# Graph attention: turned one-hots built by VectorE from loaded rows of numbers instead of by TensorE transposes

## The edit

The receivers' numbers within their blocks are now also kept as rows in DRAM (`rel_tab`, bf16, one row of 128 per chunk), written in the stage before attention, where GpSimd's loads of the next chunk rows wait for that store. In attention SyncE loads the 15 rows of a group to all 128 partitions of `OHT` (bf16, now three buffers), and VectorE compares them in place with the partition's number: one tensor_scalar over 128 x 1920 bf16 per group. The 15 transposes and 4 copies of a group are gone, and so is the table `AD` with the 16 fp32 products at the stage's start. The receivers' terms are split in three bf16 pieces that add up to them; 12 small products pick the group's blocks from the pieces, and the spreading product is bf16 with 12 columns instead of fp32 with 4. VectorE adds the three pieces by one reduce, and the edge's term is added before the gather is waited for, the sender's after.

```diff
+        rel_tab = nc.dram_tensor("rel_tab", [NK, P], BF16).ap()
...
+            RELR = rows3[:, 0].bitcast(BF16)[:, 0:P]
...
+                            sp.wait_ge(s_rl, n + 1)
+                            sp.dma_start(rel_tab[n * P:(n + 1) * P], RELR).then_inc(s_rls, 16)
...
                 def chunk_rows(n):
                     pool.wait_ge(s_gi, n + 1)
                     if n >= 1:
-                        pool.wait_ge(s_gf, n)
+                        pool.wait_ge(s_rls, 16 * n)
...
+                    dve.tensor_scalar(first[:], psg[:, 1:2], -1.0, float(P), ALU.add, ALU.mult)
...
                     dve.tensor_copy(rowsf, rows3[:]).then_inc(s_gf, 1)
+                    dve.wait_ge(s_gf, n + 1)
+                    dve.tensor_scalar(RELR, rowsf[:, 1], first[:], P - 0.5, ALU.subtract, ALU.min
+                                      ).then_inc(s_rl, 1)
...
-            AD = sb("AD", [P, HEADS, NK], F32, at)
             SCR = sb("SCR", [R, 4, P], F32, at)
-            ADT = SCR[0:NB]
-            ADG = sb("ADG", [P, J, HEADS], F32, at)
+            ADT = sb("ADT", [NB, 3, HEADS, P], BF16, at)
+            ADG = sb("ADG", [P, J, 3, HEADS], BF16, at)
+            LP = sb("LP", [P, HEADS, J], F32, at)
...
-            OHT = sb("OHT", [P, J, P], F32, at)
+            OHT = sb("OHT", [P, 3, J, P], BF16, at)
...
-            OHF = OHT[:].rearrange("p j f -> p (j f)")[0:NB, 0:NK]
-            px_l = px[:, 0:R].rearrange("p (h j) -> p h j", h=HEADS)
+            pg = pt[:, 0, 0:3 * R]
+            px_l = px[:, 0:3 * R].rearrange("p (j s h) -> p h j s", s=3, h=HEADS)
...
+                def rows_of(g):
+                    row = rel_tab[g * J:(g + 1) * J].rearrange("j e -> (j e)").rearrange("(o f) -> o f", o=1)
+                    sp.dma_start(OHT[:, g % 3].rearrange("p j f -> p (j f)"), row.to_broadcast([P, J * P])
+                                 ).then_inc(s_rb[g % 3], 16)
+
+                for g in range(3):
+                    rows_of(g)
...
+                for g in range(3, N_GRP):
+                    sp.wait_ge(s_x, g + 1)
+                    rows_of(g)
...
                 def turned(g):
-                    act.wait_ge(s_x, g + 1)
-                    act.copy(ADG[:].rearrange("p j h -> p h j"), AD[:, :, bass.ds(g * J, J)])
-                    for n in range(NF):
-                        w = min(4, J - 4 * n)
-                        act.wait_ge(s_tr, g * NF + n + 1)
-                        if n == NF - 1:
-                            act.wait_ge(s_mk, g + 1)
-                            act.copy(KT[:], pk).then_inc(s_kc, 1)
-                        act.copy(OHT[:, 4 * n:4 * n + w, :].rearrange("p a b -> p (a b)"), pt[:, n % 2, 0:w * P]
-                                 ).then_inc(s_te, 1)
+                    act.wait_ge(s_x, g + 3)
+                    act.wait_ge(s_tr, g + 1)
+                    act.copy(ADG[:].rearrange("p j s h -> p (s h) j"), pg.rearrange("p (q j) -> p q j", j=J)
+                             ).then_inc(s_ag, 1)
+                    act.wait_ge(s_tk, g + 1)
+                    act.wait_ge(s_mk, g + 1)
+                    act.copy(KT[:], pk).then_inc(s_kc, 1)
 
                 for n in range(3):
                     act.copy(idx[:, n, :], SRC[:, n * J:(n + 1) * J]).then_inc(s_i, 1)
                 act.wait_ge(s_at, 1)
-                act.copy(ADT.rearrange("b h p -> b (h p)"), pt[0:NB, 0, :]).then_inc(s_ac, 1)
-                for n in range(HEADS * CQ):
-                    act.wait_ge(s_ad, n + 1)
-                    act.copy(AD[:, n // CQ, (n % CQ) * CW:(n % CQ + 1) * CW], pu[:, n % 2, 0:CW]).then_inc(s_ae, 1)
-                act.wait_ge(s_ae, HEADS * CQ)
+                act.copy(ADT[:, 0].rearrange("b h p -> b (h p)"), pt[0:NB, 0, :]).then_inc(s_ac, 1)
                 keys(0)
+                act.wait_ge(s_ad, 1)
+                act.copy(ADT[:, 1], SCR[0:NB]).then_inc(s_ac, 1)
                 turned(0)
...
-                def turn_one_hot(g, u, banks):
-                    for n in banks:
-                        if n == 0:
-                            pe.wait_ge(s_o, g + 1)
-                        pe.wait_ge(s_te, g * NF + n + 1)
-                        for j in range(4 * n, min(4 * n + 4, J)):
-                            mm = pe.transpose(pt[:, n % 2, (j % 4) * P:(j % 4 + 1) * P], OH[:, u % 4, j, :], ident[:])
-                        if n == NF - 1:
-                            hold(pe, s_kb, g + 1)
-                            mm = pe.transpose(pk, KB[:].rearrange("p h j -> p (h j)"), ident[:])
-                        mm.then_inc(s_tr, 1)
-
-                def spread(g, chunks):
+                def block_terms(g):
+                    for q in range(3 * HEADS):
+                        mm = pe.matmul(pg[:, q * J:(q + 1) * J], ADT[:, q // HEADS, q % HEADS, :],
+                                       OHB[0:NB, bass.ds(g * J, J)], start=True, stop=True)
+                    mm.then_inc(s_tr, 1)
+
+                def turn_keys(g):
+                    hold(pe, s_kb, g + 1)
+                    pe.transpose(pk, KB[:].rearrange("p h j -> p (h j)"), ident[:]).then_inc(s_tk, 1)
+
+                def spread(g, u, chunks):
 
                     if chunks[0] == 0:
                         pe.wait_ge(s_l, g + 1)
+                        pe.wait_ge(s_ag, g + 1)
+                        pe.wait_ge(s_ot, g + 1)
                     for j in chunks:
-                        if j % 4 == 0:
-                            pe.wait_ge(s_te, g * NF + j // 4 + 3)
-                        mm = pe.matmul(px_l[:, :, j], OHT[:, j, :], ADG[:, j, :], start=True, stop=True)
+                        mm = pe.matmul(px[:, j * 3 * HEADS:(j + 1) * 3 * HEADS], OHT[:, u % 3, j, :],
+                                       ADG[:, j].rearrange("p s h -> p (s h)"), start=True, stop=True)
                     if chunks[-1] == J - 1:
                         mm.then_inc(s_x, 1)
...
                     sums(g - 2, u - 2, (4,))
                     if left != 0:
-                        turn_one_hot(g + 1, u + 1, (0,))
+                        block_terms(g + 1)
 
                     hold(pe, s_cm, g + 1)
                     pe.matmul(pc[0:1, 0:R], CM[:, 0:1], ident[0:R, 0:R], start=True, stop=True)
                     pe.matmul(pc[0:1, R:2 * R], CM[:, P - 1:P], ident[0:R, 0:R],
                               start=True, stop=True).then_inc(s_row, 1)
                     if left != 0:
-                        turn_one_hot(g + 1, u + 1, range(1, NF))
+                        pe.wait_ge(s_kc, g + 1)
+                        turn_keys(g + 1)
...
+                def turned_one_hot(g, i, u):
+                    k = u % UN
+                    dve.wait_ge(s_rb[k % 3], 16 * ((UN // 3) * (i + u // UN) + k // 3 + 1))
+                    rows_ = OHT[:, k % 3].rearrange("p j f -> p (j f)")
+                    dve.tensor_scalar(rows_, rows_, coli[:], None, ALU.is_equal).then_inc(s_ot, 1)
...
                     messages(g - 1, u - 1)
+                    dve.wait_ge(s_x, g + 4)
+                    c.mark(dve.tensor_reduce(LP[:], px_l, AX.X, ALU.add))
                     blocks(g - 2, 8)
+                    c.join()
+                    c.mark(dve.tensor_tensor(LP[:], LP[:], AE[:, :, bass.ds(g * J, J)], ALU.add))
+                    sums(g - 2, u - 2, (8,))
 
                     if left == 0:
                         dve.wait_ge(s_g[u % 4], 16 * J * ((UN // 4) * i + u // 4) + 16 * END)
                     else:
                         dve.wait_ge(s_g[u % 4], 16 * J * ((UN // 4) * i + u // 4 + 1))
                     a_src = G[:, u % 4, :, C_HEAD:XW:HW].rearrange("p j h -> p h j")
-                    c.mark(dve.tensor_tensor(L[:], a_src, AE[:, :, bass.ds(g * J, J)], ALU.add))
-                    sums(g - 2, u - 2, (8,))
-                    dve.wait_ge(s_x, g + 2)
                     c.join()
-                    c.mark(dve.tensor_tensor(L[:], L[:], px_l, ALU.add))
+                    c.mark(dve.tensor_tensor(L[:], a_src, LP[:], ALU.add))
                     sums(g - 2, u - 2, (9,))
...
                     sums(g - 2, u - 2, (12,))
+                    if left != 0:
+                        turned_one_hot(g + 1, i, u + 1)
                     if left is None or left >= 2:
                         one_hot(g + 2, u + 2)
```

More of the change, by code:

```diff
@@ L1336, in product_and_norm @@
             s_bk = sem("q_bk", at)
+            s_rl = sem("q_rl", at)
+            s_rls = sem("q_rls", at)
             s_bs = [sem(f"q_bs{k}", at) for k in range(2)]
@@ L1396, in product_and_norm @@
             blk_row = sb("blk_row", [1, 2, P], I16, at)
+            first = sb("first", [P, 1], F32, at)
             AR = sb("AR", [P, 3, 8, P], F32R, at)
@@ L1479, in _ @@
                     sp.wait_ge(s_bs[k], 16 * ((KC - k + 1) // 2))
+                sp.wait_ge(s_rls, 16 * KC)
             @block.gpsimd
@@ L1991, in attention @@
             s_tr = sem("a_tr", at)
-            s_te = sem("a_te", at)
+            s_tk = sem("a_tk", at)
```

(42 more changed lines are left out.)

## The computation

```python
def gat(x, src, dst, edge_attr, W, W_edge, att_src, att_dst, att_edge, bias):
    ...
    x_l = (x @ W).reshape(N, H, C)                    # N = 6250, H = 4, C = 32
    a_src = jnp.einsum('nhc,hc->nh', x_l, att_src)
    a_dst = jnp.einsum('nhc,hc->nh', x_l, att_dst)    # the receivers' terms
    e = (attr_all @ W_edge).reshape(-1, H, C)
    a_edge = jnp.einsum('ehc,hc->eh', e, att_edge)
    logits = leaky_relu(a_src[src_all] + a_dst[dst_all] + a_edge, 0.2)
    m = segment_max(logits, dst_all)
    p = exp(logits - m[dst_all])
    alpha = p / segment_sum(p, dst_all)[dst_all]
    return segment_sum(alpha[:, :, None] * x_l[src_all], dst_all) + bias

h = relu(layernorm(x)); x = x + sage_block(h, edge_index, ...)
h = relu(layernorm(x)); x = x + gat(h, edge_index, edge_attr_16, ...)
```

## Where the time went without the edit

| | |
|---|---|
| time, median of 3 (lowest to highest) | 3612.53 us (3607.38 to 3613.9) |
| profiled execution, its own time | 3607.8 us |
| its span | 3606.0 us |
| TensorE / VectorE / ScalarE / GpSimd busy, share of the span | 82% / 72% / 35% / 54% |
| TensorE busy in 2600 to 3000 us (attention stage) | 305.35 of 400 us |
| VectorE, GpSimd busy there | 276.31, 303.02 us |
| granted TensorE clock there | 0.68 |

### Profiler output for the unedited kernel

The page is one execution under the profiler, slowest core; times in us unless marked ns, Lnnn a source line. Parts: engine busy times, 40 slices in busy tenths (PEclk is TensorE's granted clock), DMA queues, the critical chain, the costliest instruction groups (busy, mean ns, idle before and its releaser), DMA issues. The chain is left out here.

```text
span 3606.0 us, 67019 instructions
## 1 busy us (share of the span) xinstructions
PE 2941.2 (82%) x21816; PEld 2459.1 (68%) x21816; DVE 2610.6 (72%) x7447; ACT 1246.8 (35%) x2571; POOL 1935.0 (54%) x1971
## 2 busy tenths in 40 slices
PE   5799999999998899888777777777777777777774
PEld 5566666677876778677766667666676666766674
DVE  4789999996497644577666666666676666766667
ACT  4455555665454566522222222222222222221220
POOL 5430101152102233277777777777777777777773
PEclk9999999999999999866666666666666666666666
DMA  5233333464078798622222222222222222222225
GB/s 169 85 130 149 134 134 141 159 171 153 16 251 236 217 274 266 205 55 55 55 55 55 55 55 55 55 55 56 55 56 55 55 56 55 56 54 55 55 55 96
DMA packets 150466, 378.32 MB, mean 105 GB/s; under 512 B 39080, under 2 KB 87776, under 8 KB 141780
## 3 DMA queue, kind: packets, MB, share of 16 engines
q0 software_dynamic: 66640, 129.84, 17.9%
q1 hardware_dynamic: 42120, 217.23, 16.1%
q10 hardware_dynamic: 41372, 26.95, 2.6%
HBM read 255.78 MB, written 119.69 MB: 104 GB/s over the span
## 5 line engine op out<-in xcount | busy, mean ns | idle before, releaser
L2096 POOL DMA_INDIRECT G<-x_tab,idx x1611 | 1531.2, 950 | 490.7 <-issue 490.7
L2186 PE MATMUL pu<-MSG,OH 128*128 128x140 f32 x3282 | 628.6, 354 | 0.3 <-DVE ACC L2283 0.3
L2283 DVE TENSOR_TENSOR ACC<-pu,ACC 128x140 f32 x1641 | 485.1, 296 | 142.0 <-PE pu L2186 89.2
L2117 ACT COPY OHT<-pt 128x512 f32<-128x512 f32 (+1 forms) x432 | 236.6, 558 | 978.4 <-PE pt L2162 977.8
L942 PE MATMUL psR<-SPL,AE 128*128 128x384 bf16 x3038 | 568.8, 328 | 0.0
L2186 PEld LDWEIGHTS pu<-MSG,OH 128*128 128x128 f32 x3282 | 561.8, 247 | 3.7 <-DVE ACC L2283 1.2
L909 ACT CAST AE<-psA 128x784 bf16<-128x784 f32 x496 | 397.6, 813 | 319.3 <-PE psA L932 318.6
L2175 PE MATMUL px<-ADG,OHT 128*128 128x4 f32 x3240 | 465.1, 270 | 0.0
L2175 PEld LDWEIGHTS px<-ADG,OHT 128*128 128x128 f32 x3240 | 437.1, 212 | 10.4
L1024 DVE TENSOR_TENSOR OHL<-iol,LH 128x1024 bf16<-128x1024 bf16 (+1 forms) x496 | 395.6, 798 | 21.9 <-PE psA L932 18.7
L2208 PE MATMUL pc<-ident,L 128*60 128x128 f32 x108 | 42.2, 391 | 450.2 <-DVE L L2351 450.2
(11 more groups left out here) (421 smaller groups left out, 3911.3 us busy)
## 6 DMA issues: line engine op xcount, KB each, us to landing
a_tab<-AE SPq DMA_DIRECT2D x62, 1568.0 KB
AE<-a_tab SPq DMA_DIRECT2D x60, 800.0 KB, 6.3
AE<-a_tab SPq DMA_DIRECT2D x60, 768.0 KB, 7.7
G<-x_tab,idx POOLq DMA_INDIRECT x1611
at_in<-in_edge_attr SPq DMA_DIRECT2D x26, 250.0 KB
room<-in_edge_attr ACTq DMA_DIRECT2D x24, 250.0 KB
ae_t<-room ACTq DMA_DIRECT2D x13, 256.0 KB, 5.9
AE<-ae_t SPq DMA_DIRECT2D x1, 3328.0 KB, 11.9
```

What stands on the lines that cost most here:

```text
L2096: pool.indirect_dma_start(G[:, u % 4, j, :], None, x_tab, bass.IndirectOffsetOnAxis(ap=idx[:, u % 4, j:j + 1], axis=0)).then_inc(s_g[u % 4 ...
L2117: act.copy(OHT[:, 4 * n:4 * n + w, :].rearrange("p a b -> p (a b)"), pt[:, n % 2, 0:w * P]).then_inc(s_te, 1)
L2186: mm = pe.matmul(pu[:, k[0], k[1]:k[1] + MW], OH[:, u % 4, j, :], MSG[:, u % 2, j, :], start=True, stop=True)
L2283: dve.tensor_tensor(a, pu[:, k[0], k[1]:k[1] + MW][:, None, :], a, ALU.add).then_inc(s_c, 1)
```

## On the chip

Change in run time: +0.73%.

The changed kernel took 3634.48 us (median of 9 runs, 3624.8 to 3643.17) against 3609.08 us of the kernel before, run beside it (10 runs, 3599.01 to 3616.07): ratio 1.0073, 95% interval 1.0056 to 1.009, so 20 to 32 us slower. The profiled execution took 3630.75 us, its span is 3628.9 us.

The account below looks back on a forecast made before the run. It took GpSimd's issue of gathers in attention as the bound: 3612 us, minus 1 for a shorter tail, plus 36 for gathers held by the new compare, about 3647; it predicted 3645 us, range 3611 to 3690.

Parts of the forecast that it names:

- What bounds the stage: Attention: GpSimd's issue of 1,356 gathers, 950 ns each with 413.2 us between, sets the pace; TensorE and ScalarE savings are off the path.
- forecast 1 to 2: Attention, VectorE: new compare, reduce and addition take 1 to 2 us a group and fit into its 3.5 us wait.
- The main cause: Attention: the new bf16 SBUF-to-SBUF compare, once a group, holds GpSimd's gather issue, adding 32 to 43 us over 107 groups.
- one of 0.94 us for one in which VectorE pauses: Kernel before: a gather's issue took 4.47 us under back-to-back bf16 SBUF instructions, the next 0.94 with VectorE pausing.
- The rival that the prediction named: Attention: compare falls where a gather isn't held, or is too short to hold; about 3611 us; within 0.2% had chance 0.2.
- The size of the hold: Attention: compare at most 1.1 us, partly in time GpSimd doesn't need; 0.3 to 0.4 us of hold a group, 36 us taken.
- The stage before attention: Stage before attention: its stores, like attention's loads to 128 partitions, cost the end nothing.
- saved behind the last gather (forecast: 1): Attention's tail: logits after the last gather are shorter by one small addition, about 1 us less.
- The forecast of 35 us more: Whole kernel: 3612 us, less 1 for the tail, plus 36 of hold, about 3647 us.

## Looking back

### Why the prediction was right in its cause and too high in its size

**What bounds the stage: right.** The prediction said that GpSimd's issue of gathers sets the pace of attention, and that work taken from TensorE and ScalarE is off the path. TensorE's busy time fell from 2941.2 to 2435.0 us, and the gathers, without a wait in either kernel, did not come faster. VectorE had 3.5 us a group to spare and has 3.1 with the compare added (its work grew by 0.8 us a group, forecast 1 to 2).

**The main cause: right, and shown.** The change made the kernel 0.73% slower (1.0056 to 1.009), about 26 us, and most of it is the new compare, a tensor_scalar over 128 x 1920 bf16 with its tensors in SBUF, that holds GpSimd while it issues a gather. With the compare written as a tensor_tensor with its fixed operand in PSUM, and everything else of the change left in, the compare took 2.14 us instead of 0.72, no gather under it was held, the time from the first gather to the last fell from 2038.0 to 2016.3 us (2021.8 before the change) and the kernel took 1.0011 (0.9996 to 1.0026) of the kernel before. With nothing but such a compare (1760 columns, read by nobody) put into the kernel before, the same length rose from 2021.8 to 2055.1 us and the kernel took 1.0083 (1.0067 to 1.01). A slower instruction made a faster kernel, because it is another engine that sets the end. That the operand counts, and not only the kind of instruction, is shown by a pair of fp32 scans of 0.41 us that all these kernels have. Over the eight traces, begun 0.05 to 0.19 us ahead of a gather, the one with both inputs in SBUF lengthened it in 268 cases of 268, the one with an input in PSUM in none of 12.

The prediction had read from the kernel before that a gather is held while such an instruction runs, and took one of 0.94 us for one in which VectorE pauses. That reading was too strong. VectorE paused for the first 0.29 us of that gather only and then ran this, with two inputs in SBUF, without any hold (5 such cases of 5 in that stage):

```profile
747.79 0.69 DVE L1024 TENSOR_TENSOR OHL<-iol,LH 128x1024 bf16<-128x1024 bf16 x1 [0.33 <-PE psA L932]
```

The gather began at 747.50 and ended at 748.44. The rival that the prediction named, a compare in a part of the gather that isn't held, so has a real mechanism; it didn't come true, since in 98 of 108 groups the changed kernel's compare reached 0.2 to 0.6 us into a gather that began under it, where it holds.

The Trainium skill, "SBUF — State Buffer", section "Who interferes with whom", says that VectorE in its two-port modes and GpSimd share a pair of SBUF ports by an exclusive lock, that tensor_scalar can enter such a mode, and that an instruction with at most one SBUF input outside these modes doesn't contend; the two runs above agree. The same page of the Trainium skill gives "blocked until DVE-end + ~115 ns" for a transfer under a tensor_copy (section "A bandwidth-pool intuition that's wrong (but worth ruling out)"). Where the compare was moved 2.15 us later, the held gather ended 0.12 us behind it, which agrees; where the compare ended early in a gather, the gather ended 0.82 us behind it, so the figure isn't the whole story. The page of the Trainium skill also says that whoever has the pair has it for the whole instruction. For the issue of a gather the runs show otherwise: in the changed kernel a compare that began 0.8 to 0.9 us into a gather's 0.94 us ran in 0.71 us and left that gather at 0.94 to 0.96 (78 cases of 78).

**The size of the hold: too high.** The prediction took 0.3 to 0.4 us a group, 36 us in all, from an estimate of the compare (at most 1.1 us) and the guess that part of it falls into time that GpSimd doesn't need. The gathers took 16.2 us more over 108 groups, 0.15 us each; the gathers that overlap the compare are 23.9 us longer in sum, 0.22 us a group, and 7.7 us of small lengthenings (up to 0.18 us each) that the kernel before has were lost. Of these some 6 us come from the scan with both inputs in SBUF: it lengthened 61 gathers in the kernel before and 2 in the changed one, where it falls elsewhere against them. The compare is 0.72 us long, of which mostly 0.3 to 0.4 us reach into the held gather. The sum hangs on where VectorE's instructions lie against the gathers: put alone into the kernel before, a little shorter and mostly 0.28 us later against the gathers, the compare held them 30.4 us, and as the small lengthenings stayed, the length grew by 33.3 us. So the size was partly a matter of place, which no row of the kernel before told, and that the time came within 11 us of the forecast is in part luck.

**The stage before attention: missed.** The prediction said that the rows and stores there cost the end nothing. The rows and stores alone, put into the kernel before, took 1.0018 (1.0005 to 1.0031) of its time, about 6.5 us. The changed kernel's profile had suggested GpSimd's wait for the store:

```profile
POOL rows L1518 <- DMA rel_tab<-rows: 76.4, 7, 35.1
...
POOL rows L1518 <- DVE ek4i L1892: 48.9, 2, 45.9
```

(engine, line, waited for, us, times, longest). But GpSimd had waited there in the kernel before, for other things:

```profile
POOL rows L1510 <- DVE ek4i L1883: 107.7, 5, 45.4
```

With the wait for the store taken out the part still took 1.002 (1.0007 to 1.0033). A wait of an engine that has slack cost nothing that these runs can show, and 76.4 us of it was no sign of a loss. What is left is VectorE's added work and SyncE's stores. In the changed kernel's timeline of that stage

```profile
1305.71 0.35 DVE L1901 CAST AE<-rows 128x384 f32<-128x384 int32 x1
1306.09 0.29 DVE L1903 TENSOR_SCALAR rows<-AE,first 128x128 bf16<-128x128 f32 x1
1306.30 0.69 DVE L1813 TENSOR_TENSOR SUMS<-SUMS,OVG 128x512 f32<-128x512 f32 x1
```

it is 0.59 us from the conversion to the addition behind it, and in the kernel before

```profile
1301.52 0.35 DVE L1892 CAST AE<-rows 128x384 f32<-128x384 int32 x1
1301.79 0.68 DVE L1805 TENSOR_TENSOR SUMS<-SUMS,OVG 128x512 f32<-128x512 f32 x1
```

0.27 us: 0.32 us a time, the same in 10 of the 13 chunks, at most 4 us in all. Whether they are on the path isn't shown, since VectorE waits 4.5 to 4.6 us for TensorE shortly before these rows in both kernels. What makes the 6.5 us stays open.

**The sum.** 16.2 us more from the first gather to the last, 6.5 us in the stage before and 1.2 us saved behind the last gather (forecast: 1) make 21.5 us; the times say 26 (20 to 32). The forecast of 35 us more had one term too large (36 for 16.2) and one at nothing that took 6.5, and they made up for each other in part.

### What to carry to other kernels

Where GpSimd's issue of gathers sets the pace, look at every instruction of VectorE by its operands before its length: one that has all its tensors in SBUF can hold the gathers, and one with an operand in PSUM, even three times as long, held none here. How much such an instruction costs is set by where it falls against the gathers; shifting it may change nothing (1.0077 after a shift of 2.15 us), so take the hold away and don't try to dodge it. A long wait that a change gives to an engine with slack is not its cost until a run without the wait shows it.

### What the hardware showed that I had not expected

A gather's issue of 0.94 us can be held at two places, not all along. A compare of 0.71 us that ended 0.3 us into a gather lengthened it by 0.2 us, and one of 0.67 us that ended 0.56 us into it by 0.44: the gather's end lay 0.81 to 0.82 us behind the compare's. One that began 0.18 to 0.48 us into it held it until 0.12 us behind its own end (0.13 in one case); a bf16 tensor_tensor of 0.69 us with two inputs in SBUF, begun 0.28 us into a gather of the first block's stage (the row at 747.79 us above), did not (5 cases of 5), so at the second place the compare holds and that one doesn't. One that began with the gather (at most 0.03 us before it, at most 0.1 us behind), and ended 0.2 to 0.3 us ahead of the gather's end, held nothing (10 cases of 10 in the kernel with the compare moved, 16 of 16 in the one with the compare alone). And where the compare began about 0.5 us into a gather, it was VectorE that waited: in 30 of 108 groups of the kernel with the compare moved it took 0.84 to 0.95 us instead of 0.71, and the gather 0.94 or 0.95.
